# Zero rows around the stacked operands of a forgetting attention, and an earlier stacking of its second round

### What does this kernel compute?

```python
def _L1_ffn_ref(x, sW1, sb1, sW2, sb2, rW1, rb1, rW2, rb2, gW, gb):      # Gelu
    shared_enc = _expert_stack(x, sW1, sb1, sW2, sb2).sum(0)             # gelu(x W1 + b1) W2 + b2
    weights = jax.nn.softmax(x @ gW + gb, axis=-1)
    topv, topi = jax.lax.top_k(weights, TOP_K)
    gated = (jax.nn.one_hot(topi, E_ROUTER, dtype=weights.dtype) * topv[..., None]).sum(axis=-2)
    router_out = _expert_stack(x, rW1, rb1, rW2, rb2)                    # 15 experts of 256
    return shared_enc + jnp.einsum('ebtd,bte->btd', router_out, gated) + x

def _L2_attn_ref(x, Wq, Wk, Wv, Wo, Wf):                                 # Forgetting
    q, k, v = ...                                                        # 16 heads of 8
    c = jnp.cumsum(jax.nn.log_sigmoid(x @ Wf).transpose(0, 2, 1), axis=-1)
    scores = jnp.einsum('bhid,bhjd->bhij', q, k) * scale
    scores = scores + c[..., :, None] - c[..., None, :]
    scores = jnp.where(causal, scores, NEG)
    attn = jax.nn.softmax(scores, axis=-1)
    return jnp.einsum('bhij,bhjd->bhid', attn, v).transpose(0, 2, 1, 3).reshape(b, n, d) @ Wo

x = _layernorm(x + _L1_ffn_ref(x, ...), axis=-1)
x = _layernorm(x + _L2_attn_ref(x, ...), axis=-1)
```

### Which lines change?

The maxima move from rows 67 to 69 to rows 96 to 98. The rows from 64 up of the four stacked buffers are first filled with zeros, and the units multiply 96 rows in place of 67, the scores 128 in place of 70. So that three of the four fills, and the keys of round 1 for group 0, can be written while Gelu still runs, Gelu's gated buffers `hg` and `gateT32` move into other memory. All 34 lead units and the preparation of group 0 are placed one chunk earlier or so in Gelu; both first blocks of maxima are sent before GpSimd's last work for Gelu's norm, which now has the fourth fill ahead of it. In step 5 the copy of group 1's values goes ahead of the second split and the scan.

```diff
--- before.py
+++ after.py
@@ -1414,8 +1414,11 @@
         self.b2 = w.take(P)
         a = Arena(net.work)
         self.gates = Gates(net, a, a, E1, 3, None, 0, (6, 2), (7, 3))
-        self.gateT32 = a.take(TOK)
-        self.h, self.hg = a.take(3, GW), a.take(3, GW)
+        self.h = a.take(3, GW)
+        assert a.at <= 4096
+        self.gateT32 = net.xT[0][:, TOK:ALL_TOK]
+        spare = flat(net.x[:, NT:ALL_NT, :])
+        self.hg = [spare[:, 0:GW], spare[:, GW:2 * GW], net.work[:, WORK_COLS - GW:WORK_COLS]]
 
     def pe(self, pe):
 
@@ -1446,7 +1449,7 @@
                         src = self.h[:, j % 3, :]
                     else:
                         pe.wait_ge(net["e1_gated"], j + 1 - C1S * (g + 1))
-                        src = self.hg[:, j % 3, :]
+                        src = self.hg[j % 3]
                     pe.matmul(bank[g % 2], self.w2[:, d, :], src, start=(d == 0), stop=False) \
                       .then_inc(net["e1_down"], 1)
                 if g:
@@ -1526,7 +1529,7 @@
                 dve.wait_ge(net["gate_wide"], x + 1)
                 if i >= 3:
                     dve.wait_ge(net["e1_down"], i - 2)
-                dve.tensor_tensor(out=self.hg[:, i % 3, :], in0=self.h[:, i % 3, :], in1=net.bank[6 + x % 2],
+                dve.tensor_tensor(out=self.hg[i % 3], in0=self.h[:, i % 3, :], in1=net.bank[6 + x % 2],
                                   op=ALU.mult).then_inc(net["e1_gated"], 1)
                 if g:
                     net.forget.gelu_dve(dve, ch, c)
@@ -1537,8 +1540,6 @@
         net.layer_start(pool, 3)
         self.gates.pool_sel(pool)
         for g in range(NG):
-            if g == NG - 1:
-                net.forget.clear_pool(pool)
             if g:
                 net.norm_pool(pool, LN[3] + g - 1)
             pool.wait_ge(net["gate_gateT"], self.gates.done(g))
@@ -1546,6 +1547,7 @@
             pool.tensor_copy(self.gateT32[0:48, w], self.gates.gateT[0:48, w]).then_inc(net["e1_gateT32"], 1)
             if g == 0:
                 net.norm_pool(pool, LN[3] - 1)
+        net.forget.clear_pool(pool)
 
 
 class Forgetting:
@@ -1566,10 +1568,10 @@
 
     KEY_PARTS = (3, 3, 2)
     BLOCKS, STEPS = 8, 48
-    DECAY, MAXIMA, ROWS = 64, 67, 70
+    DECAY, MAXIMA, ROWS = 64, 96, P
 
     LEAD, DELAY = 34, 3
-    DUE = ((4, 34), (6, 54), (10, 71), (14, 104), (21, 137), (28, 170), (36, 200))
+    DUE = ((4, 34), (6, 54), (10, 71), (14, 104), (21, 137), (28, 170), (35, 199), (36, 200))
     SCALES = (float(FD) ** -0.5, 1.0)
 
     LEAD_BANKS, RING_BANKS, PV_BANK, LAST_BANK = (2, 3, 0), (1, 0, 3), 2, 3
@@ -1579,13 +1581,13 @@
     SENT = ("f_sent_even_parts", "f_sent_odd_part", "f_sent_even_parts")
     OUT = 39
 
-    GELU_PE = {11: ("project",), 16: ("values",)}
-    GELU_ACT = {13: ("cast0", "abs"), 15: ("cast1", "softplus"), 17: ("cast2", "f0"), 19: ("f1",), 21: ("f2",)}
-    GELU_DVE = {14: ("rest0",), 16: ("rest1", "scan"), 18: ("sub0", "values"), 20: ("sub1",)}
-    GELU_UNITS = {**{c: (2, 2) for c in range(25, 32)}, 32: (2, 3)}
+    GELU_PE = {10: ("project",), 15: ("values",)}
+    GELU_ACT = {12: ("cast0", "abs"), 14: ("cast1", "softplus"), 16: ("cast2", "f0"), 18: ("f1",), 20: ("f2",)}
+    GELU_DVE = {13: ("rest0",), 15: ("rest1", "scan"), 17: ("sub0", "values"), 19: ("sub1",)}
+    GELU_UNITS = {**{c: (2, 2) for c in range(24, 32)}, 32: (1, 1)}
     MAIN_PE = {1: ("forth",), 2: ("project",), 4: ("values",)}
     MAIN_ACT = {1: ("xT",), 3: ("cast0", "abs"), 4: ("cast1", "softplus"), 5: ("cast2", "f0"), 6: ("f1",), 7: ("f2",)}
-    MAIN_DVE = {3: ("rest0",), 5: ("rest1", "scan", "values"), 6: ("sub0",), 7: ("sub1",)}
+    MAIN_DVE = {3: ("rest0",), 5: ("values", "rest1", "scan"), 6: ("sub0",), 7: ("sub1",)}
 
     def __init__(self, net):
         self.net = net
@@ -1600,7 +1602,7 @@
         both = a.take(4, 4096)
         self.qs = [both[:, i, :].bitcast(BF16).rearrange("p (g h t) -> p g h t", g=NG, h=8) for i in (2, 0)]
         self.ks = [both[:, i, :].bitcast(BF16).rearrange("p (g h t) -> p g h t", g=NG, h=8) for i in (3, 1)]
-        self.rows32 = [(both[:, 2, :], both[:, 3, :]), (both[:, 0, :], both[:, 1, :])]
+        self.q32, self.k32 = [both[:, 2, :], both[:, 0, :]], [both[:, 3, :], both[:, 1, :]]
         self.v = a.take(NT * 144 + 32)
         self.e = a.take(2, 4, GW)
         self.decay_parts = [a.take(3 * GW // 2).bitcast(BF16).rearrange("p (s t) -> p s t", s=3) for _ in range(NG)]
@@ -2100,23 +2102,34 @@
     def pool(self, pool, ch):
 
         net = self.net
-        self.send_maxima(pool, 0)
+        for b in range(2):
+            self.send_maxima(pool, b)
+        net.layer_start(pool, 4)
+        pool.memset(self.q32[1][64:P, :], 0.0).then_inc(net["f_filled"], 1)
+        pool.wait_ge(net["f_filled"], 5)
         net.norm_pool(pool, LN[4] - 1)
-        for b in range(1, self.BLOCKS):
+        for b in range(2, self.BLOCKS):
             self.send_maxima(pool, b)
         net.norm_pool(pool, LN[4])
 
     def clear_pool(self, pool):
 
-        pool.memset(self.v, 1.0).then_inc(self.net["f_filled"], 1)
-        pool.wait_ge(self.net["f_filled"], 1)
-
-
-    def fill_ones(self, sp, r, ones):
-
-        q, k = self.rows32[r]
-        sp.dma_start(q[self.DECAY:self.DECAY + 3, :], ones).then_inc(self.stacked(r, 0), 16)
-        sp.dma_start(k[self.MAXIMA:self.MAXIMA + 3, :], ones).then_inc(self.stacked(r, 0), 16)
+        filled = self.net["f_filled"]
+        pool.memset(self.v, 1.0).then_inc(filled, 1)
+        pool.wait_ge(filled, 1)
+        for rows in (self.q32[0], self.k32[0], self.k32[1]):
+            pool.memset(rows[64:P, :], 0.0).then_inc(filled, 1)
+        pool.wait_ge(filled, 4)
+
+    def fill_queries(self, sp, r, ones):
+
+        sp.wait_ge(self.net["f_filled"], 5 if r else 2)
+        sp.dma_start(self.q32[r][self.DECAY:self.DECAY + 3, :], ones).then_inc(self.stacked(r, 0), 16)
+
+    def fill_keys(self, sp, r, ones):
+
+        sp.wait_ge(self.net["f_filled"], 4 if r else 3)
+        sp.dma_start(self.k32[r][self.MAXIMA:self.MAXIMA + 3, :], ones).then_inc(self.stacked(r, 0), 16)
 
     def send_splits(self, sp, g):
 
@@ -2164,12 +2177,15 @@
             sp.dma_start(self.ks[r][at:at + 1, g, :, :], self.decay_parts[g][8 * r:8 * r + 8, part, :]) \
               .then_inc(self.stacked(r, g), 16)
 
-    def stack_round1(self, sp, g):
+    def stack_keys_round1(self, sp, g):
+
+        self.stack_keys(sp, 1, g)
+        self.stack_decay(sp, 1, g)
+
+    def stack_queries_round1(self, sp, g):
 
         for part in range(3):
             self.stack_queries(sp, 1, g, part)
-        self.stack_keys(sp, 1, g)
-        self.stack_decay(sp, 1, g)
 
     def send_maxima(self, eng, b):
 
@@ -2741,13 +2757,17 @@
             sp.wait_ge(net["out_ready"], LN[3])
             for dst, src in loads7:
                 load(sp, "w7_loaded", dst, src)
-            forget.fill_ones(sp, 0, io["f_ones"])
+            forget.fill_queries(sp, 0, io["f_ones"])
+            forget.fill_keys(sp, 0, io["f_ones"])
             forget.send_splits(sp, 0)
+            forget.fill_keys(sp, 1, io["f_ones"])
+            forget.stack_keys_round1(sp, 0)
             sp.wait_ge(net["out_ready"], LN[4])
-            forget.fill_ones(sp, 1, io["f_ones"])
-            forget.stack_round1(sp, 0)
+            forget.stack_queries_round1(sp, 0)
+            forget.fill_queries(sp, 1, io["f_ones"])
             forget.send_splits(sp, 1)
-            forget.stack_round1(sp, 1)
+            forget.stack_keys_round1(sp, 1)
+            forget.stack_queries_round1(sp, 1)
             sp.wait_ge(net["f_unit_read"], forget.turns[5] + 1)
             for dst, src in loads5:
                 load(sp, "w5_loaded", dst, src)
```

### What did one profiled run look like?

How to read it: one execution, slowest core, us unless ns; L and a number is a source line. 1 busy time by engine, 2 the same in 40 slices (tenths; PEclk the granted TensorE clock), 3 DMA queues, 4 the chain that set the end, 5 groups by cost and what they waited for, 6 DMA issues and landing times.

```text
span 986.4 us, 11325 instructions; the slowest of 8 cores (969.0 to 986.4 us)
## 1 busy us (share of the span) xinstructions
PE 837.9 (85%) x3930; PEld 421.8 (43%) x3930; DVE 585.4 (59%) x1714; ACT 303.6 (31%) x528; POOL 331.1 (34%) x246
## 2 busy tenths in 40 slices
PE   5889676778779999799999888698989989999963
PEld 3455344556565344344333333343333334434431
DVE  1776689999985756533423564666466433532367
ACT  2334621111110111023433623533334562423223
POOL 0012588888893835711000001010000013434213
PEclk9999999888989999999999999767578898999776
DMA  8102300000002300021000403330030000000200
GB/s 234 45 1 74 114 1 1 2 1 1 1 2 73 111 1 1 1 82 33 0 1 0 77 1 44 73 53 1 1 145 2 1 1 1 0 1 0 86 0 6
DMA packets 16484, 31.34 MB, mean 32 GB/s; under 512 B 4911, under 2 KB 13344, under 8 KB 15008
## 3 DMA queue, kind: packets, MB, share of 16 engines
q1 hardware_dynamic: 15660, 30.52, 11.3%
q0 software_dynamic: 768, 0.10, 0.1%
HBM read 28.71 MB, written 1.70 MB: 31 GB/s over the span
## 4 chain that ended last, share of the span: by engine, by line
PE 57%; DVE 25%; issue 7%; POOL 4%; ACT 4%; DMA 3%; POOLq 0%; SPq 0%; DVEq 0%; ACTq 0%
PE banks L1435 6%; PE banks L1450 5%; DVE work L883 4%; PE banks L1872 4%; PE banks L1850 4%; PE banks L2216 3%; PE banks L1831 3%; PE banks L2260 3%; DVE late_weights L2071 3%; PE banks L2217 3%; DVE work L921 3%; DMA work<-late_weights 2%; PE banks L615 2%; DVE work L914 2%; PE banks L1318 1%
## 5 line engine op out<-in xcount | busy, mean ns | idle before, releaser
L987 POOL TENSOR_TENSOR work<-work 128x1024 f32<-128x1024 f32 x64 | 142.7, 2259 | 7.5 <-ACT work L808 6.4
L2071 DVE TENSOR_REDUCE late_weights<-banks 128x1 f32<-128x512 f32 (+3 forms) x192 | 97.7, 551 | 50.3 <-PE banks L1833 31.4
L1897 ACT ACTIVATE work<-banks 128x1024 f32<-128x1024 f32 (+3 forms) x96 | 75.4, 811 | 110.2 <-PE banks L1852 76.7
L1529 DVE TENSOR_TENSOR work<-work,banks 128x512 f32<-128x512 f32 x60 | 41.1, 687 | 82.3 <-ACT work L1501 81.4
L2181 POOL DMA_DIRECT2D work<-late_weights x24 | 12.6, 532 | 224.7 <-DVE late_weights L2068 150.9
L883 DVE SCALAR_TENSOR_TENSOR work<-banks,work 128x1024 f32<-128x1024 f32 x64 | 76.8, 1212 | 12.8 <-PE banks L694 12.4
L236 POOL TENSOR_TENSOR rstd<-variance_eps,constants 128x4 f32<-128x4 f32 (+1 forms) x17 | 17.0, 997 | 193.3 <-DVE variance_eps L220 193.2
L694 PE MATMUL banks<-work 128*128 128x512 bf16 x128 | 42.1, 415 | 45.2 <-DVE work L883 44.4
L1831 PE MATMUL banks<-work 67*128 67x512 bf16 (+3 forms) x192 | 70.9, 408 | 8.6 <-DVE work L2041 4.7
L629 PE MATMUL banks<-constants,work 128*128 128x128 f32 x512 | 74.0, 293 | 4.0 <-DVE expert_weights L897 3.9
L1435 PE MATMUL banks<-xT,expert_weights 128*128 128x512 f32 x136 | 74.9, 635 | 2.3 <-ACT work L1501 2.3
(11 more groups left out here) (327 smaller groups left out, 1507.2 us busy)
## 6 DMA issues: line engine op xcount, KB each, us to landing
expert_weights<-in_e_w SPq DMA_DIRECT2D x2, 2176.0 KB
late_weights<-in_t_tw SPq DMA_DIRECT2D x1, 2048.0 KB, 9.9
work<-split_q SPq DMA_DIRECT2D x32, 64.0 KB
expert_weights<-in_t_tw SPq DMA_DIRECT2D x1, 2048.0 KB, 7.9
work<-split_k SPq DMA_DIRECT2D x8, 192.0 KB
expert_weights<-in_e_wg SPq DMA_DIRECT2D x1, 1152.0 KB, 5.2
expert_weights<-in_e_wu SPq DMA_DIRECT2D x1, 1152.0 KB, 7.6
expert_weights<-in_e_wd SPq DMA_DIRECT2D x1, 1152.0 KB, 9.9
```

The costliest lines, as they stand in the source:

```text
L987: pool.tensor_tensor(out=e, in0=bc(fx[:, h, :], 2, PKEYS), in1=bc(ed[:, PH + h, :], 1, PKEYS), op=ALU.mult).then_inc(net["p_pairs"], 1)
L1897: act.activation(self.e[:, n % 2, 2 * pair:2 * pair + 2, lo:GW], net.pairs[2 + pair][:, :].rearrange("p (q t) -> p q t", q=2)[:, :, lo:GW] ...
L2071: dve.reduce_max(self.m[:, r, 2 * it + half, h:h + 1], bank[:, 0:width], AX.X).then_inc(net["f_unit_read"], 1)
```

### What were the times without the change?

| quantity | value |
|---|---|
| time, median of 3 runs | 982.78 us (980.67 to 987.0) |
| profiled execution | 988.16 us, slowest core's span 986.4 us |
| spans of the 8 cores | 969.0 to 986.4 us |
| busy over the span: TensorE, VectorE, ScalarE, GpSimd | 837.9, 585.4, 303.6, 331.1 us |
| share of TensorE and of VectorE in the chain of waits | 57%, 25% |

### Did it help?

Change in run time: -2.6%.

The changed kernel takes 957.3 us (median of 955.58, 957.34 and 958.45), the one before 981.7; the ratio is 0.974, 95% interval 0.969 to 0.979. The forecast of 961 us, range 946 to 979, held. All times here are of undisturbed executions: in some executions the cores of a die run slower at a lower clock, and these are left out.

The account below looks back on a forecast made before the run. TensorE was taken to bound the kernel from about 604 to 810 us, at a low clock. From 982.8 us, 6.5 for the stalls and 15 for the clock were subtracted, giving 961 us, range 946 to 979.

Parts of the forecast that it names:

- Busy time alone does not explain the low clock: In 660:680 TensorE is busy 19.19 of 20 us at clock 0.66; in 580:600, 17.32 of 20 at 1.00.
- the clock off whole spans: Cores differ by granted clock: core 0 at 0.918 took 969.0 us, core 5 at 0.908 took 986.4.
- The clock term: In the 100 us slow stretch, more rows and fewer stalls lift the clock from about 0.66 to 0.85 or more: 13 to 17 us.
- the waits taken off it: VectorE, busy 15.50 of 20 us in 660:680, then ends many waits, leaving 13 to 17 us of clock gain.
- The sum for the two stalls, 6 to 7 us: Two TensorE stalls of 3.36 and 4.69 us removed, against a wait in Gelu and a fill: net 6 to 7 us.
- The stall on the maxima of the second block (block 1): TensorE idles 3.36 us for block 1's maxima, delayed behind stacking traffic; sending those rows earlier removes it.
- The stall on the values copy: TensorE idles 4.69 us for the values copy; putting it before the second split and the scan removes this.
- The wait inside Gelu for the last lead maxima: A new wait inside Gelu, about 1 us, set against the stalls removed.
- The fill of 4096 columns after Gelu: One fill after Gelu, about 3.7 us, mostly beside other work, set against the stalls removed.
- The strongest way to a slower time, 995 us: Zero rows do nothing for the clock; denser units, earlier stacking and the Gelu wait cost some 12 us net; slower: 0.05.

### Why was the prediction right, and what in it was mis-sized?

**The main cause is the clock, and the clock comes from the rows.** In the stretch from Forgetting's first turned slot (its first finished output, turned by TensorE) to the next layer the kernel before needs 164.5 us and the changed one 142.4, which is 22.1 of the 24.4 us gained. With all moves kept and the rows taken back to 67 and 70 the stretch takes 164.4 us again, and the kernel 981.9 us, 0.9965 (0.9928 to 1.0003) of the time before. With the rows alone the kernel takes 964.7 us against 983.7, and the stretch 149.2. So the zero rows carry the main part of the gain, not the earlier stacking. One window per core over this stretch shows how (times are medians over the eight cores, each row by itself; the clock is their mean):

| stretch, us | length | TensorE busy | TensorE idle | clock |
|---|---|---|---|---|
| before | 164.5 | 146.3 | 18.7 | 0.81 |
| moves alone (rows taken back) | 164.4 | 148.1 | 15.4 | 0.79 |
| rows alone | 149.2 | 127.4 | 22.1 | 0.93 |
| the change | 142.4 | 124.0 | 19.4 | 0.95 |

From before to the change TensorE's busy time fell by 22.3 us, and its idle time did not fall at all. With more rows to multiply, its work took less time.

**"Busy time alone does not explain the low clock" held, and was the step that mattered.** Before, in 640 to 740 us, TensorE of the slowest core was busy 89.05 of 100 us at a granted clock of 0.64; after, 82.36 of 100 at 0.93. The Trainium skill, "TensorE: Matmul & The Clock Gate", section "What's actually happening", says that the gate follows how busy the engine has been and that activity releases the throttle. In this case the busy time of the trace does not tell the level: the less busy kernel had the higher clock. That pair alone would not prove it, because at a low clock the same matmuls take longer and busy time grows (a matmul of the values, the same before and after, took a mean of 628 ns before and 518 after). What decides is that taking back the rows, and nothing else, takes the clock back. Between the six kernels with the moves kept, the clock rose steadily with the rows multiplied by the units and the scores together: 0.72 at 137, 0.80 at 163, 0.83 at 166, 0.92 at 195 in two different splits, 0.95 at 224. How the chip weighs them was not tried, nor were rows other than zero.

The prediction also read the clock off whole spans, core 0 at 0.918 against core 5 at 0.908. That mean does not order the cores (core 3, at 0.905, took 977.0 us, and core 5 took 986.4). The clock in 640 to 740 us does better: core 0 had 0.80 there and needed 160.9 us for the stretch, core 5 had 0.64 and needed 173.9.

**The clock term was too small because of the waits taken off it.** The prediction let TensorE's time fall by over a fifth in 100 us, then took off what VectorE would hold up, and kept 13 to 17 us. The fall was about right: a fifth and more of 100 us is some 22 us, and the busy time over the whole stretch fell by 22.3, as the clock in 640 to 740 us, a mean over the cores, rose from 0.73 to 0.95. What was taken off for waits hardly came: TensorE's idle time in the stretch rose by 0.7 us. With the rows alone it rose by 3.4 us, and the stretch gained 15.3 us, inside the 13 to 17. The moves took those waits away again. VectorE's busy time in the 100 us of the slowest core rose from 60.89 to 77.02, so it came nearer to being the limit without becoming it.

**The sum for the two stalls, 6 to 7 us, was wrong in its terms: the moves gave 1.0 us where the stalls lay.** The head of Forgetting, from Gelu's last bias matmul to the first turned slot, got 4.2 us shorter (30.9 to 26.7), Gelu 3.2 us longer (163.7 to 166.9). Both numbers are the same with the old rows (26.8 and 166.5) and both are gone with the rows alone (31.2 and 163.8), so they belong to the moves.

- The stall on the maxima of the second block (block 1), 3.36 us, did go: its rows now leave before the stacking traffic, and the scores that had waited for them start after 0.16 us.
- The stall on the values copy did not. It was 4.69 us and is 5.40. The copy does come first now, but the maxima that free TensorE's banks stand behind the second split and the scan in VectorE's queue, and these wait for ScalarE. The step that failed was to count the named releaser as the only one: taken away, the next in the same queue ends the wait at nearly the same time.
- The wait inside Gelu for the last lead maxima was put at about 1 us. It is 2.25 us in the trace, the longest single wait of TensorE in Gelu's end, and Gelu as a whole is 3.2 us longer.
- The fill of 4096 columns after Gelu, put at 3.7 us beside other work, took 3.51, and GpSimd then waited 0.18 us for the norm's input. VectorE's small operation that makes this input took 0.77 us beside the fill, 0.17 before, so some 0.6 us of the fill did show.

**That the total came close is in part luck.** By stage the gain is 22.1 us in the stretch where 15 were put on the clock, 1.0 us in Gelu and the head where 6.5 were put on the stalls, and 2.9 us in the next layer's up matmuls (107.5 to 104.6), which the prediction had not counted. That last term is not traced: it is there with the rows alone (103.8) and with the moves alone (104.9), and single cores of the kernel before had 104.5 us already. So 957.3 came out where 961 was forecast. By cause the sum looks better than it was: with the rows first, they are worth 19.0 us and the moves about 7 more (964.7 to 957.3). But those 7 us do not come from the two stalls, and with the old rows the moves give next to nothing (0.9965 of the time, 0.9928 to 1.0003).

**The strongest way to a slower time, 995 us, did not come.** It needed zero rows to do nothing. Its other half was there in small: Gelu did grow by 3.2 us.

**What stays open.** In the stretch behind the head the moves cut TensorE's idle time by about 3 us with either number of rows (18.7 to 15.4 with the old ones, 22.1 to 19.4 with the new). With the new rows its busy time fell by 3.4 us as well; with the old ones it rose by 1.8, and the stretch was no shorter. Why the busy time moved these two ways is not shown: each is one profiled execution, and the cores of the kernel with the old rows differ among themselves by up to 21 us (152.9 to 174.2). Of the idle time, the wait for the last turn is 1.0 us in place of 2.3 on the slowest cores; the rest was not followed.

### What carries over to other kernels?

Where TensorE is almost always busy and its granted clock is still well under 1, look at how many rows of the array the matmuls use: here rows of zeros, which cost nothing in the matmul's time, were worth 19 us by themselves. Compare the same stretch on all cores first; cores of one run that differ in clock and in time for the same work give an estimate of what the clock is worth. Here the two cores at 0.80 and 0.64 differed by 13.0 us, so a rise from 0.73 to 0.95 would by that be worth some 18 us, an estimate; 22 were measured. Test two changes that go together also one at a time: the moves were worth about 7 us behind the rows, and next to nothing without them. And when a stall is removed by moving one operation, look at what stands behind it in the same in-order queue before counting the whole stall.

### What did the runs show of the hardware?

Rows filled with zeros raised the granted clock, gradually and not in a step: 96 rows of scores gave 0.80, 99 gave 0.83, 128 gave 0.92 with the units at 67. They cost TensorE nothing. The scores' matmuls before, with minimum, median and maximum in ns, and those of 512 columns by themselves, with busy time and mean:

```profile
L1850 PE MATMUL banks<-work x192: 219/378/634, 605.3 to 801.7; 70*128 70x512 bf16 x96, 70*128 70x384 bf16 x32, 70*128 70x256 bf16 x32, 70*128 70x128 bf16 x32
L1850 PE MATMUL banks<-work 70*128 70x512 bf16 x96 | 39.6, 500 | 8.8 <-DMA work<-late_weights 8.8
```

and after:

```profile
L1852 PE MATMUL banks<-work x180: 217/328/634, 611.2 to 772.9; 128*128 128x512 bf16 x84, 128*128 128x384 bf16 x32, 128*128 128x256 bf16 x32, 128*128 128x128 bf16 x32
L1852 PE MATMUL banks<-work 128*128 128x512 bf16 x84 | 27.7, 406 | 7.0 <-DMA work<-late_weights 6.7
```

The shortest and the longest of all widths are the same within 2 ns at 70 and at 128 rows. At one width, 512 columns, the short ones take 0.38 to 0.39 us in either timeline, and the mean falls from 500 to 406 ns, since more of them run at the higher level. (12 of the 512-column records of after are missing from the trace, so the two medians over all widths are not to be compared.) The Trainium skill, "TensorE: Matmul & The Clock Gate", section "Why this matters for your kernels", says that a matmul over 32 rows takes as long as one over 128; the trace agrees for 70 and 128.
